# A two-layer graph network on one core: weights of the first octet signalled apart, the product of two matrices moved behind it, and the first pair of chunks normalised ahead of the last piece of nodes

**Trace summary.** The page is one execution under the profiler, slowest core; times in us unless marked ns, Lnnn a source line. Parts: engine busy times, 40 slices in busy tenths (PEclk is TensorE's granted clock), DMA queues, the critical chain, the costliest instruction groups (busy, mean ns, idle before and its releaser), DMA issues.

```text
span 4007.8 us, 57198 instructions
## 1 busy us (share of the span) xinstructions
PE 2951.4 (74%) x17879; PEld 2669.6 (67%) x17879; DVE 1283.4 (32%) x2630; ACT 773.5 (19%) x1402; POOL 2957.9 (74%) x3143
## 2 busy tenths in 40 slices
PE   1888877778777788787757777777777677777777
PEld 1777766777776777676756666666666666666666
DVE  5533333333333333333322222222222222222222
ACT  5210110011001100110122222222222222222222
POOL 6577777777777777777757777777777777777776
PEclk9765566565656665656678888888888888888888
DMA  7122222222222222222322222222222222222222
GB/s 190 41 69 74 66 66 69 74 66 66 68 74 66 66 68 74 66 66 69 78 62 67 73 73 71 71 73 73 71 71 73 74 71 71 73 73 71 71 73 68
DMA packets 273041, 290.22 MB, mean 72 GB/s; under 512 B 119044, under 2 KB 217352, under 8 KB 271690
## 3 DMA queue, kind: packets, MB, share of 16 engines
q0 software_dynamic: 100096, 205.00, 20.2%
q1 hardware_dynamic: 158143, 65.59, 6.5%
q10 hardware_dynamic: 14765, 19.20, 1.8%
HBM read 257.47 MB, written 32.06 MB: 72 GB/s over the span
## 4 chain that ended last, share of the span: by engine, by line
POOL 69%; issue 25%; PE 2%; SPq 1%; DVE 1%; ACT 1%; DMA 1%; POOLq 0%; ACTq 0%; DVEq 0%
POOL gath L510 69%; SPq L379 1%; PE psum L1134 1%; PE psum L1114 1%; ACT nodes L578 1%; POOLq L541 0%; PE psum L1180 0%; DMA win_b<-in_m 0%; DVE gath L916 0%; DVE edge_stats L824 0%; DMA xh_table<-x_block 0%; POOLq L508 0%; DVE early_rows L916 0%; PE psum L1157 0%; PE psum L1160 0%
## 5 line engine op out<-in xcount | busy, mean ns | idle before, releaser
L510 POOL DMA_INDIRECT gath<-a_table,idst x1564 | 1477.7, 945 | 511.0 <-issue 476.3
L510 POOL DMA_INDIRECT gath<-h_table,idst x1500 | 1417.2, 945 | 501.7 <-issue 456.2
L1134 PE MATMUL psum<-onehot,gath 128*128 128x112 f32 x6192 | 1237.0, 382 | 397.2 <-DVE gath L916 396.3
L1134 PEld LDWEIGHTS psum<-onehot,gath 128*128 128x128 f32 x6192 | 1168.6, 290 | 431.5 <-DVE gath L916 401.0
L916 DVE TENSOR_TENSOR gath<-gath,psum 128x1024 f32<-128x1024 f32 x388 | 472.6, 1218 | 2574.1 <-DMA gath<-h_table,idst 1089.8
L1094 PE MATMUL psum<-ident_h,onehot 128*112 128x128 bf16 x1564 | 161.8, 263 | 566.9 <-DVE onehot L901 566.6
L1114 PE MATMUL psum<-w_rbf_s,lhs 6*128 6x128 f32 x3064 | 567.7, 355 | 0.0
L1114 PEld LDWEIGHTS psum<-w_rbf_s,lhs 6*128 6x128 f32 x3064 | 520.6, 260 | 33.5 <-issue 27.5
L1094 PEld LDWEIGHTS psum<-ident_h,onehot 128*112 128x112 bf16 x1564 | 134.4, 166 | 596.6 <-issue 596.6
L901 DVE TENSOR_TENSOR onehot<-rel,psum 128x896 f32<-128x896 f32 x392 | 425.0, 1084 | 14.7
L1117 PE MATMUL psum<-win_b,lhs 128*128 128x128 f32 x3128 | 419.0, 289 | 1.1 <-ACT lhs L705 1.1
(11 more groups left out here) (131 smaller groups left out, 1415.4 us busy)
## 6 DMA issues: line engine op xcount, KB each, us to landing
gath<-a_table,idst POOLq DMA_INDIRECT x1564
gath<-h_table,idst POOLq DMA_INDIRECT x1500
lhs<-in_ef SPq DMA_DIRECT2D x195, 64.0 KB, 2.1
win_b<-b_table SPq DMA_DIRECT2D x196, 56.0 KB, 1.9
idst<-in_ids SPq DMA_DIRECT2D x382, 8.0 KB
nodes<-in_x ACTq DMA_DIRECT2D x5, 1120.0 KB
h_table<-nodes ACTq DMA_DIRECT2D x5, 1120.0 KB
x_block<-in_x SPq DMA_DIRECT2D x25, 224.0 KB
```

Of the source, the lines that this page charges most:

```text
L510: pool.indirect_dma_start(out=gath[0:rows, r, t, :], out_offset=None, in_=table, in_offset=bass.IndirectOffsetOnAxis(ap=idst[0:rows, r, t: ...
L1134: last = nc.tensor.matmul(ps_sum, messages[:, t, :], onehot[0:rows, r % 2, t, :], start=(t == 0), stop=(t == k - 1))
```

**Starting point.**

- time, median of 3: 4004.32 us (4004.1 to 4009.0)
- the profiled execution's own time: 4009.58 us
- its span: 4007.8 us
- busy: PE, DVE, ACT, POOL: 2951.4, 1283.4, 773.5, 2957.9 us
- the chain that ended last: POOL 69%, issue 25%, PE 2%, the rest 1% or less each
- gathers of layer 0 from h_table, L510: 1500, 1417.2 us busy, 945 ns each

**Reference program.**

```python
edge_index = jnp.stack([src, dst])                      # 200000 edges, sorted by dst; 12500 nodes of 128 features
h = jnp.maximum(_layernorm(x, axis=-1), 0.0)
# layer 0
x_edge = h[src] * (edge_attr_6 @ W_rbf.T)
out = jnp.zeros_like(h).at[dst].add(x_edge)
x = x + (jax.nn.silu(out @ W1.T + b1) @ W2.T + b2)
h = jnp.maximum(_layernorm(x, axis=-1), 0.0)
# layer 1
messages = jax.nn.silu(concatenate([h[src], h[dst], edge_attr_16]) @ M1 + mb1) @ M2 + mb2
agg = jax.ops.segment_sum(messages, dst, num_segments=h.shape[0])
h_new = jax.nn.silu(concatenate([h, agg]) @ M3 + mb3) @ M4 + mb4
x = x + (h_new + h)
```

**Patch.** TensorE waits for two weights (w_rbf and w1) on a semaphore of their own before the first octet; the other weights are loaded behind the octet's edge features, and their semaphore is waited for behind the octet. There TensorE, with ScalarE's copies, also makes the product of m2 and m3. VectorE takes the statistics of the first pair of chunks and the pair's factors before those of the last piece of nodes, and ScalarE normalises that pair before the last piece. ScalarE copies the sums of the first two chunks behind the last piece.

```diff
--- before.py
+++ after.py
@@ -226,6 +226,7 @@
         x_loaded = sems("x_loaded", PIECES)
         dst_loaded = sem("dst_loaded")
         weights_loaded = sem("weights_loaded")
+        early_weights_loaded = sem("early_weights_loaded")
         extremes_ready = sem("extremes_ready")
         extremes_spread = sem("extremes_spread")
         extremes_summed = sem("extremes_summed")
@@ -300,7 +301,7 @@
         y_ready = sem("y_ready")
         out_stored = sem("out_stored")
 
-        N_WEIGHTS = 15 + RING
+        N_WEIGHTS = 13 + RING
         H_STORES = 32 * PIECES
 
         from_one = [*mixed, *acc_added, *sums_copied, turned_copied, w2_done, x2_ready, ht_copied,
@@ -368,12 +369,13 @@
                          ).then_inc(dst_loaded, 16)
             sp.dma_start(dst_t, dst[FULL * CHUNK:N_EDGES].rearrange("(a e) -> a e", a=1)
                          ).then_inc(dst_loaded, 16)
-            for tile, src in ((w_rbf_s[:, :], w_rbf_t), (m2_s[:, :], m2), (m3b_s[:, :], m3[HID:2 * HID, :]),
-                              (mb2_s[:, :], mb2.rearrange("a f -> f a")), (w1_s[:, :], w1_t)):
-                sp.dma_start(tile, src).then_inc(weights_loaded, 16)
+            for tile, src in ((w_rbf_s[:, :], w_rbf_t), (w1_s[:, :], w1_t)):
+                sp.dma_start(tile, src).then_inc(early_weights_loaded, 16)
             for c in range(OCTET):
                 sp.dma_start(lhs_of(c)[0:N_RBF, :], rbf[c * N_RBF:(c + 1) * N_RBF, :]).then_inc(early_feats_loaded[c], 16)
-            for tile, src in ((w2_s[:, :], w2_t), (m1a_s[:, :], m1[0:HID, :]), (m1b_s[:, :], m1[HID:2 * HID, :]),
+            for tile, src in ((m2_s[:, :], m2), (m3b_s[:, :], m3[HID:2 * HID, :]),
+                              (mb2_s[:, :], mb2.rearrange("a f -> f a")),
+                              (w2_s[:, :], w2_t), (m1a_s[:, :], m1[0:HID, :]), (m1b_s[:, :], m1[HID:2 * HID, :]),
                               (m3a_s[:, :], m3[0:HID, :]), (m4_s[:, :], m4), (b1_s[:, :], b1), (mb3_s[:, :], mb3),
                               (b2_s[:, :], b2), (mb1_s[:, :], mb1.partition_broadcast(ROWS)), (mb4_s[:, :], mb4)):
                 sp.dma_start(tile, src).then_inc(weights_loaded, 16)
@@ -652,17 +654,21 @@
             nc.scalar.copy(chunk_lo[:, :], ps_lo).then_inc(lo_placed, 1)
             normalise_piece(0)
             normalise_piece(1)
+            normalise_piece(2)
+            normalise_piece(3)
+            normalise_edges(0)
+            normalise_piece(4)
+            copy_sums(0, 0)
+            copy_sums(0, 1)
+            for pair in range(1, RING):
+                normalise_edges(pair)
+                copy_sums(0, 2 * pair)
+                copy_sums(0, 2 * pair + 1)
             act.wait_ge(m2_turned, 1)
             nc.scalar.copy(m2_t[:, :], ps_m2t).then_inc(m2_turned_copied, 1)
             act.wait_ge(m23_done, 1)
             nc.scalar.copy(m2_s[:, :], ps_m23).then_inc(m23_copied, 1)
             nc.scalar.copy(mb23_s[:, :], ps_mb23).then_inc(m23_copied, 1)
-            for n in range(2, PIECES):
-                normalise_piece(n)
-            for pair in range(RING):
-                normalise_edges(pair)
-                copy_sums(0, 2 * pair)
-                copy_sums(0, 2 * pair + 1)
             n_sweeps = sweeps(act)
             early = steer(act)
 
@@ -853,8 +859,11 @@
             spread(span_spread, span3)
             dve.wait_ge(counted_anew[0], 1)
             piece_stats(0)
-            for n in range(1, PIECES):
+            for n in range(1, PIECES - 1):
                 piece_stats(n, piece_rstd(n - 1))
+            edge_stats_of(0)
+            finish(piece_rstd(PIECES - 2), edge_rstd_steps(0))
+            piece_stats(PIECES - 1)
             finish(piece_rstd(PIECES - 1))
 
             dve.wait_ge(lo_placed, 1)
@@ -1046,8 +1055,6 @@
                 if c:
                     add_window(0, 0, c - 1)
 
-            edge_stats_of(0)
-            finish(edge_rstd_steps(0))
             sweeps_and_steer()
             for pair in range(RING):
                 if pair + 1 < RING:
@@ -1074,12 +1081,7 @@
             pe.wait_ge(extremes_spread, 1)
             nc.tensor.matmul(ps_lo[:, FULL:N_CHUNKS], ones_row[:, :], lo_t[:, :], start=True, stop=True)
             nc.tensor.matmul(ps_lo[:, 0:FULL], ones, lo_spread, start=True, stop=True).then_inc(extremes_summed, 1)
-            pe.wait_ge(weights_loaded, 16 * N_WEIGHTS)
-            nc.tensor.transpose(ps_m2t, m2_s[:, :], ident[:, :]).then_inc(m2_turned, 1)
-            pe.wait_ge(m2_turned_copied, 1)
-            nc.tensor.matmul(ps_m23, m2_t[:, :], m3b_s[:, :], start=True, stop=True)
-            nc.tensor.matmul(ps_mb23, mb2_s[:, :], m3b_s[:, :], start=True, stop=True).then_inc(m23_done, 1)
-            pe.wait_ge(m23_copied, 2)
+            pe.wait_ge(early_weights_loaded, 32)
             for layer in range(2):
 
                 pe.sem_inc(summed[layer], RING)
@@ -1262,6 +1264,13 @@
                 if c + 1 < OCTET:
                     products(0, 0, (c + 1) // RING, (c + 1) % RING, early_h=True)
             products(0, 0, 2, 0)
+            pe.wait_ge(weights_loaded, 16 * N_WEIGHTS)
+            pe.wait_ge(acc_added[0], done(OCTET - 1))
+            nc.tensor.transpose(ps_m2t, m2_s[:, :], ident[:, :]).then_inc(m2_turned, 1)
+            pe.wait_ge(m2_turned_copied, 1)
+            nc.tensor.matmul(ps_m23, m2_t[:, :], m3b_s[:, :], start=True, stop=True)
+            nc.tensor.matmul(ps_mb23, mb2_s[:, :], m3b_s[:, :], start=True, stop=True).then_inc(m23_done, 1)
+            pe.wait_ge(m23_copied, 2)
             n_sweeps = sweeps(pe)
             early = steer(pe)
             edge_sweeps(0, block_part0, {3: (3,), 5: (5,), 6: (6, 7)}, {0: (3,), 1: (5, 6), 3: (7,)})
```

**Predicted.** The prediction took the time as the start of GpSimd's gather stream plus a fixed rest. The octet 22.3 us earlier, less 2.9 for the product, gave net 19.4: 4004.3 - 19.4, or 3985 us, between 3980 and 3994.

**Outcome.** Change in run time: -0.35%.

The changed kernel takes 3990.46 us in the median of 12 (3983.9 to 3996.37), the kernel before 4004.40 in the same comparison: 0.9965 of the time before, 95% interval [0.9956, 0.9974], or 14 us less. The profiled execution of the changed kernel was its fastest, 3983.9 us, and that of the kernel before, 4009.58 us, slower than all of its twelve timed runs, so the 25.7 us between the two spans overstate the change. The start of GpSimd's stream, moved by 18.16 us in these two traces; the other 7.5 us lie behind it.

The account below looks back on a forecast made before the run.

Parts of the forecast that it names:

- the time is where the stream starts, plus a fixed rest: GpSimd's row gathers, 69% of the span, start at 168.39 us; the whole 19.4 us gain reaches the end.
- ScalarE would copy the first sums near 78.7 and the first projection come near 79.0: ScalarE's copy about 78.7 us after the last piece; TensorE's first projection moves from 100.67 to about 79.0.
- The octet's start, forecast 22.3 us earlier: TensorE's first eight chunks: second sum follows the first projection at once, so the octet comes about 22.3 us earlier.
- the pair's factors at 52.5, as forecast: VectorE should have the factors for the first pair of chunks near 52 us, in time for ScalarE.
- The feared late arrival of the pair's rows: Gathered rows so late that ScalarE reaches the pair only at 88.66 us: 4011 us; slower was given 0.02.
- the octet moves as a block: TensorE's first eight chunks: the octet comes about 22.3 us earlier, with only the product's 2.9 us given back.
- the product costs 2.9 us behind the octet: TensorE's matrix product, now between octet and ninth chunk, gives back about 2.9 us, read from 60.75 to 63.12.

Follow-up runs that it names:

- second trace: The changed kernel run and profiled once more with no edit: median 3992.08 us, 13.6 us under the kernel before (0.9968); the profiled execution took 3992.65 us.

**Why the prediction was right, and where it was some 5 us too hopeful.**

The main cause of the 14 us gained: ScalarE reaches the first pair of chunks at 63 us in place of 88.66, because it no longer stands 16 us for a matrix product that waits for all weights, and because one piece of nodes goes behind the pair. The first octet therefore starts 22.6 to 23.4 us earlier on TensorE, and GpSimd's stream of gathers, which runs from the ninth chunk's index load to the end of the run, starts 13.1 to 18.2 us earlier in three traces of the changed kernel than at 168.39 in the one of the original. The forecast of 3985 us, with 3980 to 3994 as its range, was faster by 19.4 us; 3990.46 was measured. (The octet's length is taken here from its first sum to the end of the ninth chunk's products.)

- **That the time is where the stream starts, plus a fixed rest.** Right. In eight traces of five variants and the original, the stream started anywhere from 148.5 to 168.4 us, and the rest took 3835 to 3837 in six of them; the other two, 3831.9 and 3839.4, come from the fastest execution of the changed kernel (3983.9 us) and from one of the original (4009.58 us) that was slower than all its timed runs. In no trace of a variant was the rest longer than the original's, so the traces show nothing of the gain given back later; how long the original's rest usually is, this one trace cannot tell to within some 3 us.
- **That ScalarE would copy the first sums near 78.7 and the first projection come near 79.0.** Right within 1.3 us: the copy stood at 77.5 to 77.9 and the projection at 77.8 to 78.2 in three traces, 22.5 to 22.9 us earlier; 21.7 were forecast. The octet's start, forecast 22.3 us earlier, came 22.6 to 23.4 us earlier. In the first trace VectorE had the pair's factors at 52.5, as forecast. The feared late arrival of the pair's rows did not happen: VectorE took their statistics without a wait at 45.45.
- **That either part helps by itself.** The product moved behind the octet alone brought 9.2 us, the pair put ahead of the last piece alone 5.9, both 13.6, timed beside the same runs of the original. The two sum to 15.1, which agrees within intervals of some 4 us to either side.
- **That the octet moves as a block, so that what its start gains its end gains too.** This step failed. The octet took 64.76 us in the one trace of the original and 65.41, 70.45 and 70.23 in three traces of the changed kernel. The products of a chunk (a group of 16 matmul records, eight of them in the octet) take 2.05 to 2.25 us or 3.78 us, and 4 of 8 groups were slow in the original, 2, 6 and 6 in the changed kernel. Step by step, three groups that were fast in the original and slow in the second trace (70.45 us; its execution took 3992.65) account for 5.4 of its 5.7 us more (steps longer by 1.81, 1.72 and 1.85). The first of these steps, from the third chunk's sum to the fourth's, in the original and then in the second trace of the changed kernel:

```profile
111.44 3.65 PE L1134 MATMUL psum<-onehot,gath 128*128 128x112 f32 x16 [1.16 <-DVE gath L916]
115.02 2.05 PE L1114 MATMUL psum<-w_rbf_s,lhs 6*128 6x128 f32 x16
...
118.47 3.55 PE L1134 MATMUL psum<-onehot,gath 128*128 128x112 f32 x16 [1.00 <-DVE gath L916]
```

```profile
88.31 3.73 PE L1136 MATMUL psum<-onehot,gath 128*128 128x112 f32 x16 [1.94 <-DVE gath L925]
91.97 3.78 PE L1116 MATMUL psum<-w_rbf_s,lhs 6*128 6x128 f32 x16
...
97.15 3.73 PE L1136 MATMUL psum<-onehot,gath 128*128 128x112 f32 x16 [0.70 <-DVE gath L925]
```

A row of before and one of after must not be subtracted as if a TensorE group had one duration.
- **That the product costs 2.9 us behind the octet.** This term was too small. Without the product behind it (in the original, with the pair put ahead alone, and in the changed kernel with the product left out) TensorE goes from the start of the ninth chunk's products to the next projection in 5.7 to 6.0 us, whether those products take 2.05 or 3.78: the entry into the loop runs beside them. With the product it takes 9.7 us at the fast pace and 11.9 to 12.4 at the slow one, so the product costs 3.8 to 6.4 us. From the end of ScalarE's last copy of the product to that projection it is 5.6 to 6.1 us in all five traces with the product there: the entry then begins only behind the product and is no longer hidden. The 2.9 us were read from a place where no entry into a loop followed. In the changed kernel with the product left out the stream came at 148.46 with 6 slow groups, against 154.91 and 155.33 with it, also with 6; and the time was 3988.2 against 3992.1, 3.9 us, the low end of that range.

The sum for the second trace of the changed kernel, whose execution (3992.65 us) was near the median of its runs: 23.4 us earlier at the first sum, 5.7 lost in the octet, 4.3 between its end and the next projection, leave 13.4; the stream was 13.5 us earlier. That the times beside it differ by 13.6 us is in part luck: the spans of these two traces differ by 17.0 us, and 3.5 of them lie behind the stream, because the one trace of the original is of an execution that took 5 us more than the median of its runs. The forecast took a gain read from that execution off the median of the others. Some of the gain read there may belong to that execution alone: there TensorE could begin the product, behind the last weight, at 60.2 us, and with the pair put ahead alone, where the weights are loaded in the same order, at 57.3. How much of the missing 5 us this explains is not known without a second trace of the original.

The pace of the products goes with TensorE's granted clock; why the clock falls is open. Windows of single groups show the clock, first a fast and a slow group of the second trace of the changed kernel, then a slow one of the kernel with TensorE fed ahead of the octet, by matmuls that repeat the first chunk's products (the columns are the stretch, its length, the busy time and count of PE, PEld, DVE, ACT and POOL, the granted clock as a share of the full one, the DMA share and GB/s):

```profile
100.81:102.98 2.17, 2.17 (x18) 2.05 (x17) 2.17 (x13) 2.06 (x6) 1.87 (x2) 0.92 0.30 76
110.07:113.85 3.78, 3.78 (x18) 3.56 (x17) 0.00 (x0) 0.25 (x1) 2.87 (x4) 0.50 0.20 53
```

```profile
110.31:114.09 3.78, 3.78 (x18) 3.56 (x17) 0.00 (x0) 0.25 (x1) 2.87 (x4) 1.00 0.20 52
```

The first is close to the upper level (2.4 GHz, 1.00), the second is the lower one (1.2 GHz, 0.50). The third contradicts them, but in each of the eight traces the record reads 1.00 until it first falls, between 77 and 122 us, and beside slow groups too: in the fed kernel up to 122.2 us, while the first five groups took 3.78 us each. There the durations are to be trusted and not the record. Behind the first fall the two go together without exception: of 47 groups in the eight octets, the 28 at 3.78 us had 0.50 and the 19 at 2.05 to 2.25 us had 0.90 to 1.00. Averages over the whole octet mix both parts of the record and mislead, as those of the first and second traces of the changed kernel and of the fed one show, with 2, 6 and 7 slow groups:

```profile
70.72:136.13 65.41, 52.17 (x271) 48.44 (x271) 34.97 (x118) 26.91 (x73) 40.05 (x43) 0.74 0.24 66
```

```profile
69.92:140.37 70.45, 60.65 (x271) 56.07 (x271) 35.08 (x118) 27.33 (x74) 41.21 (x44) 0.58 0.23 63
```

```profile
68.85:140.21 71.36, 61.97 (x271) 57.38 (x271) 34.78 (x118) 28.80 (x78) 41.25 (x44) 0.87 0.23 62
```

The Trainium skill (TensorE: Matmul & The Clock Gate, "Seeing it yourself") warns that the clock's trace events have been seen to be unreliable; the fed trace agrees, with 1.00 beside 3.78 us. The same page of the Trainium skill ("Part 1: The HAM clock gate") says that the number of matmuls at the low level differs from run to run of one kernel, which it tells of the matmuls at a kernel's start; the 2, 6 and 6 slow groups of three traces agree, though they lie 70 us into the run.

Filling the idle time ahead of the octet did not help: with the first chunk's products repeated there until 66 us, 7 of 8 groups were slow all the same. Nor does the count follow that idle time across the other traces: 2 slow groups behind 17 us, 4 behind 26 and 55, 2 and 6 behind 48 to 49. In seven of the eight traces the record first fell while TensorE stood idle between two groups of matmuls within the octet (at 77.3 us in the second trace of the changed kernel, where it waited from 75.8 to 77.8 for ScalarE's first copy), and in the eighth just behind such a wait. No run varies these waits, so it is not shown that they are the cause. Whether the original's octet scatters as much is not known, since only one trace of it was taken; so it is not shown that the change made the octet slower, only that its length in one trace was no measure for the next.

**What to carry to other kernels.**

Where one engine's stream runs from some point to the end of the run, follow what releases its first instruction, and take every wait out of that chain that serves only later work; both halves of this change helped alone, by 9.2 and 5.9 us, and their gains added up within the scatter. When work moves to the seam between straight code and a loop, price it from the start of the last matmuls ahead of the seam, because an entry of 5.6 to 6.1 us was hidden beside them: work with a round trip over another engine cost 2.9 us in the open and 3.8 to 6.4 us there. A forecast of a gain below half a per cent from one trace needs a second look at what differs from execution to execution, here TensorE's pace in 65 us and, it may be, the time at which the weights land; and a gain read from one execution belongs beside that execution's own time, here 4009.58 us, not beside the median.

**What the runs showed of the hardware.**

- The same 16 matmul records of a chunk's products take 2.05 to 2.25 or 3.78 us in neighbouring steps, at a granted clock of 0.90 to 1.00 or of 0.50 once the record has first fallen, and which of the two changes from execution to execution of one kernel (2, 6 and 6 of 8 slow).
- Feeding TensorE in three bursts of 7.2 us with 1.4 to 1.5 us between them, ahead of the octet, left it at the slow pace (3.6 us per 16 records, then 3.78 in 7 of 8 groups).
- The record of the granted clock read 1.00 in every trace up to its first fall, also while groups ran at the slow pace (five of them in the fed kernel, up to 122.2 us).
- From the end of the last work that TensorE waited for to its first projection in the loop there lay 5.6 to 6.1 us; where the ninth chunk's products came last, 5.7 to 6.0 us from their start, whether they took 2.05 or 3.78 us.
